# An attention and Mamba block on one core: group norm and softplus split by pairs, layer scales moved off GpSimd, other PSUM banks

### What does this kernel compute?

```python
# block 1
xn = group_norm(x, 8 groups) * gamma + beta
q, k, v = split(w_qkv @ xn)
out = softmax(q.T @ k * C**-0.5) @ v.T
h = x + w_proj @ out + b_proj
# block 2
u = layer_norm(h over channels) * norm_g + norm_b
z, xBC, dt = in_w @ u                       # 64, 128, 4 rows
dt = softplus(dt + dt_bias)
xs, Bm, Cm = silu(conv4(xBC) + conv_b)      # causal, over tokens
y = scan(exp(dt * A), dt * xs, Bm, Cm) + D * xs
y = y * silu(z); y = y * rsqrt(mean(y * y) + eps) * rms_w
o = out_w @ y
gate = sigmoid(se2 @ relu(se1 @ mean_tokens(o) + b1) + b2)
result = h + o * gate
```

### What does the change do?

Group norm runs pair by pair: statistics, moments, the group matmul, the root and the centring of pair 0 no longer stand together with those of pair 1. The layer scale (h to u) leaves GpSimd: VectorE does it for pair 0 and ScalarE, with scale and bias, for pair 1. The residual of pair 1, before one VectorE operation on each piece, becomes a ScalarE scaling out of PSUM and a GpSimd addition. Softplus is done for each pair on its own, in half-size operands, so 22 steps stand where 11 stood. The transposes of h of both pairs go to one bank and are copied at once; the convolutions of the pairs have banks of their own. The RMS factor of the squeeze input is taken into the squeeze matmul in place of a multiplication on VectorE. One filler of 2,048 columns is cut to 512, and the lists of all engines are reordered.

The diff, cut to its core:

```diff
-    ("group", 0): 2048,
+    ("group", 0): 512,
 }
...
         ps_mixv = bank[4]
-        ps_group = bank[5]
...
-        ps_hT = [bank[4], bank[5]]
+        ps_hT = bank[5]
         ps_uT = bank[6]
-        ps_conv = [bank[7], bank[3]]
+        ps_conv = [[bank[4], bank[3]], [bank[4], bank[5]]]
...
-            pool.wait_ge(s_gve, PAIRS)
-            nc.gpsimd.tensor_tensor(grs[:, :], gve[:, :], minus_half[:, 0:PAIRS], ALU.pow).then_inc(s_grs, 1)
+            for p in range(PAIRS):
+                pool.wait_ge(s_gve, p + 1)
+                nc.gpsimd.tensor_tensor(grs[:, p:p + 1], gve[:, p:p + 1], minus_half[:, 0:1], ALU.pow).then_inc(s_grs, 1)
...
+                pool.wait_ge(s_xT, PAIRS)
+                pool.wait_ge(s_yn, NT * (b + 1))
+                nc.gpsimd.tensor_tensor(h[:, p, b:K:BP, :], yn[:, b, :, :], xT[:, p, b:K:BP, :], ALU.add)\
+                    .then_inc(s_h[p], 1)
...
                                         minus_half[:, 0:BP], ALU.pow).then_inc(s_yrs, 1)
             layer_rstd(0, 0)
-            layer_scale(0, 0)
             layer_rstd(0, 1)
-            layer_scale(0, 1)
+            residual(1, 0)
+            residual(1, 1)
             layer_rstd(1, 0)
-            layer_scale(1, 0)
             layer_rstd(1, 1)
-            layer_scale(1, 1)
             masked_decay(0, 0)
             masked_decay(0, 1)
             masked_decay(0, 2)
+            wide_decay(0)
+            masked_decay(0, 3)
             mask_products(0)
-            masked_decay(0, 3)
             masked_decay(1, 0)
             masked_decay(1, 1)
-            wide_decay(0)
+            wide_decay(1)
             masked_decay(1, 2)
-            wide_decay(1)
-            masked_decay(1, 3)
             mask_products(1)
             rms_rstd(0, 0)
+            masked_decay(1, 3)
             rms_rstd(0, 1)
...
+            def layer_scale(p, b):
+                act.wait_ge(s_lnm, b + 1)
+                for i in range(NT):
+                    nc.scalar.activation(u[:, p, i, b, :], h[:, p, BP * i + b, :], ACT.Identity,
+                                         scale=lrs[:, p, b, i:i + 1], bias=lnm[:, b, i:i + 1]).then_inc(s_u[p], 1)
+            def attended(p, b):
+                act.wait_ge(s_rden, b + 1)
+                for i in range(NT):
+                    nc.scalar.activation(yn[:, b, i, :], ps_y[b][:, (C + 1) * i:(C + 1) * i + C], ACT.Identity,
+                                         scale=rden[:, p, b, i:i + 1]).then_inc(s_yn, 1)
             def layer_affine(p):
...
+            attended(1, 0)
+            attended(1, 1)
             layer_affine(0)
-            h_copy(0)
+            layer_scale(1, 0)
+            dt_exp(0)
+            layer_scale(1, 1)
             conv_tanh(0, 0)
             layer_affine(1)
             conv_tanh(0, 1)
-            dt_exp()
+            h_copy()
             c_copy(0)
+            dt_exp(1)
+            weights()
+            conv_tanh(1, 0)
+            products_copy(0)
+            decays(0, 0)
             gate_tanh(0)
-            products_copy(0)
-            weights()
-            h_copy(1)
-            conv_tanh(1, 0)
-            decays(0, 0)
-            gate_tanh(1)
...
-            for p in range(PAIRS):
                 dve.wait_ge(s_gst, p + 1)
-                nc.vector.bn_aggr(gmv[:, p, 0:2], gst[:, p, :]).then_inc(s_gmv, 1)
-            dve.wait_ge(s_gmv, PAIRS)
-            nc.vector.tensor_tensor(gsq[:, :], gmv[:, :, 0], gmv[:, :, 0], ALU.mult).then_inc(s_gsq, 1)
-            nc.vector.tensor_copy(gin[:, 0, :], gmv[:, :, 0]).then_inc(s_gin, 1)
-            nc.vector.tensor_scalar(gin[:, 1, :], gmv[:, :, 0], -1.0, None, ALU.mult).then_inc(s_gin, 1)
-            dve.wait_ge(s_gsq, 1)
-            nc.vector.scalar_tensor_tensor(gin[:, 2, :], gmv[:, :, 1], EPS, gsq[:, :], ALU.add, ALU.add)\
-                .then_inc(s_gin, 1)
-            dve.wait_ge(s_gg, 1)
-            for p in range(PAIRS):
-                nc.vector.tensor_scalar(gve[:, p:p + 1], ps_group[:, p:p + 1], ps_group[:, PAIRS + p:PAIRS + p + 1],
-                                        ps_group[:, 2 * PAIRS + p:2 * PAIRS + p + 1], ALU.mult, ALU.add)\
-                    .then_inc(s_gve, 1)
-            dve.wait_ge(s_early, 16)
-            for p in range(PAIRS):
-                nc.vector.tensor_scalar(xg[:, p, :], xc[:, p, :], ps_group[:, p:p + 1],
+                nc.vector.bn_aggr(gin[:, p, 0:2], gst[:, p, :]).then_inc(s_gmv, 1)
+            def group_moments(p):
+                dve.wait_ge(s_gmv, p + 1)
+                nc.vector.tensor_tensor(gsq[:, p:p + 1], gin[:, p, 0:1], gin[:, p, 0:1], ALU.mult).then_inc(s_gsq, 1)
+                nc.vector.tensor_scalar(gin[:, p, 2:3], gin[:, p, 0:1], -1.0, None, ALU.mult).then_inc(s_gin[p], 1)
+                dve.wait_ge(s_gsq, p + 1)
+                nc.vector.scalar_tensor_tensor(gin[:, p, 1:2], gin[:, p, 1:2], EPS, gsq[:, p:p + 1],
+                                               ALU.add, ALU.add).then_inc(s_gin[p], 1)
+            def group_variance(p):
+                dve.wait_ge(s_gg, p + 1)
+                nc.vector.tensor_scalar(gve[:, p:p + 1], ps_group[p][:, 0:1], ps_group[p][:, 2:3],
+                                        ps_group[p][:, 1:2], ALU.mult, ALU.add).then_inc(s_gve, 1)
+            def group_centre(p):
...
+            group_stats(p=1)
+            group_variance(p=0)
+            group_centre(p=0)
+            group_moments(p=1)
             dve.wait_ge(s_grs, 1)
...
                                     ALU.mult, ALU.add).then_inc(s_xn0, 1)
+            group_variance(p=1)
+            group_centre(p=1)
             def tokens(p):
...
+            def denominator(p, b):
+                dve.wait_ge(s_y, BP * p + b + 1)
+                nc.vector.reciprocal(rden[:, p, b, :],
+                                     ps_y[b][:, 0:NT * (C + 1)].rearrange("p (i c) -> p i c", i=NT)[:, :, C])\
+                    .then_inc(s_rden, 1)
...
+            def layer_scale(p, b):
+                dve.wait_ge(s_lrs, BP * p + b + 1)
+                for i in range(NT):
+                    k = BP * i + b
+                    nc.vector.tensor_scalar(u[:, p, i, b, :], h[:, p, k, :], lmv[:, p, k, 0:1],
+                                            lrs[:, p, b, i:i + 1], ALU.subtract, ALU.mult).then_inc(s_u[p], 1)
+            def layer_shift(p, b):
+                dve.wait_ge(s_lrs, BP * p + b + 1)
+                nc.vector.scalar_tensor_tensor(lnm[:, b, :], lmv[:, p, b:K:BP, 0], -1.0, lrs[:, p, b, :],
+                                               ALU.mult, ALU.mult).then_inc(s_lnm, 1)
+            def dt_argument(p):
...
                 dve.wait_ge(s_o, NT * p + i + 1)
                 nc.vector.tensor_scalar(yve[:, p, BP * i:BP * i + BP], ps_o[i][:, BP * OC:BP * OC + BP],
                                         4 * EPS * C, None, ALU.add).then_inc(s_yve, 1)
+                ov = ps_o[i][:, 0:BP * OC].rearrange("p (b c) -> p b c", b=BP)
+                nc.vector.tensor_copy(q3[:, p, i, :].rearrange("p (b c) -> p b c", b=BP), ov[:, :, C:OC])\
+                    .then_inc(s_q3, 1)
             def rms_scale(p, i):
                 dve.wait_ge(s_yrs, NT * p + i + 1)
-                rs = yrs[:, p, BP * i:BP * i + BP].unsqueeze(2)
                 ov = ps_o[i][:, 0:BP * OC].rearrange("p (b c) -> p b c", b=BP)
...
+                                        yrs[:, p, BP * i:BP * i + BP].unsqueeze(2).to_broadcast([128, BP, C]),
+                                        ALU.mult).then_inc(s_o3, 1)
             def finish(p):
...
             residual(0, 0)
...
             layer_stats(0, 1)
-            residual(1, 0)
+            denominator(1, 0)
+            layer_scale(0, 0)
+            denominator(1, 1)
+            layer_scale(0, 1)
             layer_stats(1, 0)
-            residual(1, 1)
             layer_stats(1, 1)
+            layer_shift(1, 0)
+            dt_argument(0)
+            dt_magnitude(0)
+            layer_shift(1, 1)
+            softplus(0, 0)
+            softplus(0, 1)
+            softplus(0, 2)
             conv_silu(0, 0)
-            dt_argument()
-            dt_magnitude()
+            softplus(0, 3)
+            softplus(0, 4)
+            dt_argument(1)
             conv_silu(0, 1)
-            softplus(0)
-            softplus(1)
-            softplus(2)
-            softplus(3)
-            softplus(4)
+            dt_magnitude(1)
+            softplus(0, 5)
+            softplus(0, 6)
+            softplus(0, 7)
+            softplus(0, 8)
+            softplus(0, 9)
+            softplus(0, 10)
+            softplus(1, 0)
+            softplus(1, 1)
+            token_inputs(0)
+            softplus(1, 2)
+            softplus(1, 3)
+            softplus(1, 4)
+            softplus(1, 5)
+            softplus(1, 6)
+            conv_silu(1, 0)
+            softplus(1, 7)
+            softplus(1, 8)
+            softplus(1, 9)
+            softplus(1, 10)
             gate_silu(0)
```

(158 more changed lines are left out.)

124 lines of the change are left out of this document (61 added, 63 removed).

### Where does the old version spend its time?

How to read it: one execution, slowest core, us unless ns; L and a number is a source line. 1 busy time by engine, 2 the same in 40 slices (tenths; PEclk the granted TensorE clock), 3 DMA queues, 4 the chain that set the end, 5 groups by cost and what they waited for, 6 DMA issues and landing times.

```text
span 53.7 us, 1044 instructions
## 1 busy us (share of the span) xinstructions
PE 44.6 (83%) x344; PEld 29.2 (54%) x344; DVE 31.4 (59%) x114; ACT 27.2 (51%) x74; POOL 24.1 (45%) x52
## 2 busy tenths in 40 slices
PE   0996949988999935979998999999999999992600
PEld 0334447656999634828855642363696357771400
DVE  2036830799189953003887018999877889668330
ACT  0620558197872406059659689970866474031300
POOL 5800459920009999970001999990018700045000
PEclk9999999999999999999999999999999999999975
DMA  0596000000000000000000000000000000000202
GB/s 0 119 332 276 0 0 0 0 0 0 0 0 0 0 0 6 12 0 0 0 0 0 0 0 0 18 0 0 0 0 0 0 0 0 0 0 0 98 0 98
DMA packets 868, 1.29 MB, mean 24 GB/s; under 512 B 96, under 2 KB 736, under 8 KB 864
## 3 DMA queue, kind: packets, MB, share of 16 engines
q1 hardware_dynamic: 576, 0.53, 3.7%
q10 hardware_dynamic: 288, 0.71, 3.5%
HBM read 0.97 MB, written 0.26 MB: 23 GB/s over the span
## 4 chain that ended last, share of the span: by engine, by line
PE 56%; POOL 15%; DVE 10%; issue 6%; DMA 5%; ACT 3%; DVEq 0%
PE bank L1025 14%; POOL u L291 9%; PE bank L1063 6%; DMA xc<-in_x 5%; POOL lrs L283 5%; PE bank L879 4%; PE bank L990 4%; PE bank L1071 3%; PE bank L1011 3%; PE bank L907 2%; PE bank L973 2%; PE bank L929 2%; PE bank L1037 2%; PE bank L1046 2%; POOL grs L259 2%
## 5 line engine op out<-in xcount | busy, mean ns | idle before, releaser
L1025 PE MATMUL bank<-am,after 128*128 128x512 f32 x16 | 8.0, 622 | 0.0
L296 POOL TENSOR_SCALAR_AFFINE_SELECT am<-a 128x512 f32<-128x512 f32 x8 | 5.4, 698 | 5.6 <-DVE a L666 5.6
L699 DVE TENSOR_TENSOR att<-decay,gm 128x512 f32<-128x512 f32 x8 | 6.2, 805 | 0.3 <-POOL gm L303 0.3
L315 POOL TENSOR_TENSOR yrs<-yve,minus_half 128x2 f32<-128x2 f32 x4 | 3.2, 796 | 5.2 <-DVE yve L737 5.2
L464 ACT ACTIVATE decay<-bank 128x512 f32<-128x512 f32 x8 | 4.7, 598 | 1.6 <-PE bank L1025 1.5
L674 DVE SCALAR_TENSOR_TENSOR s<-half_t,bank 128x256 f32<-128x256 f32 x4 | 1.7, 416 | 6.4 <-ACT bank L439 6.4
L830 PE MATMUL bank<-busy 128*128 128x512 bf16 x11 | 4.0, 525 | 1.2 <-DVE busy L554 1.2
L283 POOL TENSOR_TENSOR lrs<-lve,minus_half 128x2 f32<-128x2 f32 x4 | 2.8, 708 | 5.0 <-DVE lve L621 5.0
L291 POOL TENSOR_SCALAR u<-h,lmv,lrs 128x64 f32<-128x64 f32 x8 | 4.6, 581 | 0.4
L990 PE MATMUL bank<-uc,conv_w 64*64 64x256 f32 x64 | 3.9, 381 | 0.8 <-ACT uc L426 0.6
L907 PEld LDWEIGHTS bank<-vals,probT 128*128 128x128 f32 x32 | 3.9, 191 | 1.0 <-issue 0.5
(11 more groups left out here) (141 smaller groups left out, 93.1 us busy)
## 6 DMA issues: line engine op xcount, KB each, us to landing
params_late<-in_late ACTq DMA_DIRECT2D x1, 567.0 KB, 4.5
out<-res SPq DMA_DIRECT2D x2, 128.0 KB, 1.7
params_early<-in_early SPq DMA_DIRECT2D x1, 129.0 KB, 3.9
xc<-in_x ACTq DMA_DIRECT2D x1, 128.0 KB, 3.0
xc<-in_x SPq DMA_DIRECT2D x1, 128.0 KB, 2.8
```

Of the source, the lines that this page charges most:

```text
L296: nc.gpsimd.affine_select(out=am[:, p, k, :, :], in_=a[:, p, k, :].unsqueeze(2).to_broadcast([128, NH, T]), compare_op=ALU.is_ge, fill=0.0 ...
L699: nc.vector.tensor_tensor(att[:, p, k, :, :], decay[:, p, k, :, :], gm[:, p, k, :].unsqueeze(1).to_broadcast([128, NH, T]), ALU.mult)\
L1025: mm(ps_S[(K * p + k) % len(ps_S)][:, :], after[:, :], am[:, p, k, :, :].rearrange("p h t -> p (h t)"), start=True, stop=True).then_inc(s_ ...
```

### What were the times without the change?

| | |
|---|---|
| median of 2 runs | 57.09 us (56.59 to 57.58) |
| the profiled execution: its own time, its span | 55.54 us, 53.7 us |
| busy PE, DVE, ACT, POOL | 44.6, 31.4, 27.2, 24.1 us |
| chain that ended last, by engine | PE 56%, POOL 15%, DVE 10% |
| granted TensorE clock | 0.982 of full speed on average |

### Faster or slower?

Faster: a run takes 6.3% less time than it did.

| | before | changed |
|---|---|---|
| median time | 56.36 us (55.78 to 57.58, 10 runs) | 52.89 us (52.23 to 54.44, 11 runs) |
| ratio, 95% interval | | 0.937 (0.932 to 0.943) |
| span of the profiled execution (its own time) | 53.7 us (55.54) | 50.3 us (52.23) |
| busy PE, DVE, ACT, POOL | 44.6, 31.4, 27.2, 24.1 us | 43.7, 35.7, 29.3, 21.2 us |

The kernel is 6.3% faster, some 3.5 us; 1.6 us had been forecast from the first median (57.09 to 55.5 us), 1.4 us of them as the sum of the terms. The spans differ by 3.4 us.

What follows compares the result with a forecast made beforehand. Bounds in turn: the group norm's serial chain, GpSimd's four rounds, then TensorE from about 29 us. Terms 1.4 - 0.4 + 0.4 = 1.4 us, up to 2, off 57.09 us; forecast 55.5 us, between 54.1 and 57.0.

Steps and rivals of the forecast that it cites:

- the tail: Kernel's end: gating before sums of squares and a squeeze waiting only for the root save about 0.5 us, 0.4 net.
- the middle: From GpSimd's rounds to the segment sums: u of pair 1 and the segment sums about 1.4 us earlier, head included.
- the head: Group norm up to the scores: pair 0 no longer waits for pair 1's statistics, variance and aggregation; 0.65 us saved.
- GpSimd's rounds: Middle: four rounds of root and layer scale on GpSimd, filling 16 to 24 us, go when the scales move.
- The second half: From the segment sums: TensorE always busy, nothing to gain; the z projection of pair 1, moved in, costs about 0.4 us.
- The rival: VectorE limits 18 to 32 us, masked decays no earlier, second half ends later: 57.6 us; slower by over 2%: 0.09.

### Why was the prediction wrong?

The main cause of the faster time: the segment sums (the matmuls of the mask matrix with the masked decays) begin 2.49 us earlier (30.93 to 28.44 us), and 1.56 us of that lies in TensorE's own list in front of them, out of which work was taken: from the dt projection of pair 1 to the segment sums TensorE took 5.96 us before and 4.40 us after. Of the other 0.93 us, 0.65 us is the earlier start of the first scores, and 0.28 us lies between these and the dt projection. The stretch of the segment sums gave nothing (12.44 to 12.50 us), and the tail behind it 0.96 us.

No single edit holds all of this. Put back alone into the changed kernel they cost, at the end and counted behind the start of the scores: the tail 0.97 us, the order of the attention stage 0.68 us, the layer scales and the residual of pair 1 off GpSimd 0.51 us, TensorE's small work in its wait for uc (the transposed layer norm) of pair 1 0.47 us with that wait filled otherwise (2.09 us with it left empty, when the clock falls), softplus by pairs 0.30 us, the place of the z projection 0.10 us. They add up to 3.03 us, a little more than the 2.74 us gained there; they share waits and are no exact division.

- **Direction and kind, right; the size, too small.** A gain was forecast with most of the chance. The sum was 1.4 us where the spans show 3.4, and the time of 52.89 us lies below the range, which ended at 54.1. Part of the distance is the start of the reckoning: 57.09 us was the median of two executions, and ten gave 56.36. The forecast's own subtraction, 1.4 from 57.09, gives 55.7 and not 55.5 us.
- **The failed step: the size of the middle.** The prediction reckoned that u (the layer norm) of pair 1 would be ready 1.4 us earlier, 0.65 of it from the head, and that the segment sums would begin as much earlier, since TensorE must first finish the convolution of pair 1 "and now the products behind it". The products (0.70 us before, 0.64 after) had stood in front of the segment sums all along, only ahead of the convolution. And what had been taken away was not counted: before, the chain held two z projections (0.43 and 0.63 us) where the changed kernel has one (0.52), the weight product (0.32), the transposes of h of one pair (0.37) and a gap of 0.17 us. That is most of the 1.56 us. The readiness of u was reckoned too late as well, but mattered little: it came 1.95 us earlier (23.76 to 21.81 us), of which only 0.93 us reached the dt projection (24.97 to 24.04 us), because the transposes of u stood behind TensorE's convolution of pair 0, and uc, their copy, behind ScalarE's tanh steps of pair 0. The sum also left out that the attention stage was reordered, which put back alone cost 0.68 us.
- **The head, right in part by luck.** Forecast 0.65 us, and the two traces show 0.65. But in other executions with the same group norm the first scores began 0.09 to 1.23 us later than in this one. With the group norm of both pairs together again they began 0.52 us later, of which 0.20 to 0.34 us can be told from this scatter.
- **GpSimd's rounds, overrated as the cause.** They fill 7.7 us of the chain before, which looks like the bottleneck. Put back into the changed kernel they cost 0.51 us, and that in pair 0: TensorE waited 0.44 us for its u. For u of pair 1 it waited 0.15 us, since its own list, the convolution of pair 0, held it to nearly the same date. A resource that leads the chain is worth only its distance to the runner-up.
- **The second half, a small term at the wrong place.** A z projection moved there was to cost 0.4 us. It cost nothing there: from one segment sum to the next TensorE took 2.24 us with it and 2.23 us with it moved back out, as it waits for ScalarE's squares anyway. The reading that nothing is to be gained in a stretch with TensorE busy all the time was not safe either: with the sums starting 0.81 us later the same stretch took 12.16 us in place of 12.50, because TensorE then found VectorE's products ready (the first chunk outputs took 0.63 us in place of 0.96). VectorE, busy 11.83 of 12.50 us, is a second limit. The Trainium skill, "Trainium Kernel Development and Optimization", section Performance Expectations, says that matmul busy time is a bad metric of how near a kernel is to its limit, as matmuls are pipelined; these two stretches agree, TensorE shown busy throughout at either length.
- **The tail, mis-sized.** Forecast 0.4 us, measured 0.96 us (0.97 when put back). The two mechanisms were named, gating ahead of the sums of squares and an earlier squeeze, and priced at 0.5 us together. The first alone is worth 0.43 us: with the old order the gating of the second chunk began 0.92 us after the start of the carried term, with the new one 0.49, since it no longer stands behind a sum of squares that waits for TensorE.
- **The rival, refuted.** VectorE with 22 softplus steps was to become the limit from 18 to 32 us, so that the masked decays begin no earlier. They began 2.86 us earlier (29.34 to 26.48 us). Softplus for both pairs at once was 0.30 us slower, not faster, though it is 11 steps less; the masked decays began 1.49 us later and the segment sums, which had been held by TensorE's list, 0.32.

### What carries over to other kernels?

When a stage is bound in turn by a chain and by one engine's fixed list, write down for that engine everything that stands between the new input and the next stage, before and after, and price what was removed as carefully as what was added. A slow engine on the chain is worth its lead over the next limit, which is found by asking what its consumer would be doing at that date anyway. When an operation is moved or removed, ask which wait takes its place: the z projection had stood in a wait for ScalarE, and the time it freed elsewhere went into a wait for VectorE. Look in the tail for operations that stand in front of the critical one in an in-order list and wait for another engine: here one such pair, put the other way round, was worth 0.43 us.

### What did the runs show of the hardware?

- TensorE's clock fell after a short wait. With the weight product and the transposes of h moved out of TensorE's wait for uc, it was busy for 0.88 of 2 us, with a longest wait of 1.12 us, and was then granted 0.86 and 0.50 of full speed (1.2 GHz) in the stretches behind; the convolution of pair 1 took 2.61 us in the chain in place of 1.89. Four fillers of 512 columns in the wait kept it at 1.00 and saved 1.62 us by the segment sums. This is one trace of each; of ten executions without the fillers seven had a mean granted clock of 0.943 or less, of four with them none. The Trainium skill, "TensorE: Matmul & The Clock Gate", section "HAM oscillation — how this bites in real kernels", describes how waits of TensorE for a DMA, between bursts of matmuls, bring it back to the lower clock; these runs agree, though the wait here was for another engine, and shorter than those described there.
- At the start the same key projection took 0.67 us in the changed kernel's trace and 1.19 us in the one just told, with 1.00 in the clock column in both; the first scores then began at 7.97 and 9.20 us. The instructions up to there are the same in both kernels, so nothing in them chose between the two, and differences under half a us in the time were hidden by it.
- GpSimd's root for the group norm took 0.66 us with one column and 0.81 us with two (0.80 in the run that put both pairs together again). The layer norm's roots, also of two columns, took 0.70 us, so the number of columns is not all of the difference.
